# Linear attention over 64-wide heads: two-head zero-padded matmuls replaced by 64-row and 64-column tiles

## The diff under test

Scores are one matmul for each head with 64 rows and 128 columns, on the head's half of the partitions; even heads write bank 3 and odd heads bank 4, so VectorE applies the decay mask by parity. The queries are kept once (`q_feat`, one copy by ScalarE instead of two), and the memsets of `q_by_head` go. The state of a pair is stored as 128 partitions x 64, without the off-diagonal blocks: the state product is one 64x64-tile matmul per head, the update product one with 128 rows, 64 weight columns and 64 moving columns per head, and VectorE adds four 128x64 tiles for a unit instead of eight 64x64 ones. All state products of a unit come ahead of all its value products, only the first pair starts the accumulation of the bank, and the next unit's queries are turned after the last value product.

```diff
--- before.py
+++ after.py
@@ -1270,7 +1270,7 @@
         xt = [mm.sb(f"x_tile{b}", [P, P]) for b in range(B)]
         part = [mm.sb(f"q_part{n}", [P, W]) for n in range(2)]
         qr = mm.sb("qr", [P, W])
-        qbd = [mm.sb(f"q_by_head{c}", [P, HB, 2, P]) for c in range(2)]
+        qT = [mm.sb(f"q_feat{c}", [P, HB, P]) for c in range(2)]
         qd = [mm.sb(f"qd{c}", [P, HB, P]) for c in range(2)]
         k32 = mm.sb("k_fp32", [P, W])
         kf = [mm.sb(f"kf{c}", [P, HB, P]) for c in range(2)]
@@ -1278,7 +1278,7 @@
         vb = [mm.sb(f"vb{c}", [P, UH, HD]) for c in range(2)]
         wT = [mm.sb(f"wT{c}", [P, UH, P]) for c in range(2)]
         oT = [mm.sb(f"o_feat{c}", [P, HB, P]) for c in range(2)]
-        st = [mm.sb(f"att_state{b}", [P, IB, P]) for b in range(B)]
+        st = [mm.sb(f"att_state{b}", [P, IB, HD]) for b in range(B)]
         c_in = mm.sem("att_in")
         init = mm.sem("att_init")
         xt_done = mm.sem("att_xt_done")
@@ -1288,7 +1288,7 @@
         q_turned = mm.sem("q_turned")
         k32_done = mm.sem("k32_done")
         qd_done = mm.sem("qd_done")
-        qbd_done = mm.sem("q_by_head_done")
+        qT_done = mm.sem("q_feat_done")
         kf_done = mm.sem("kf_done")
         vb_done = mm.sem("vb_done")
         k_turned = mm.sem("k_turned")
@@ -1337,6 +1337,10 @@
             if not (isinstance(value, int) and value <= 0):
                 eng.wait_ge(sem, value)
 
+        def of_parity(by_head, k):
+
+            return by_head.rearrange("p (j k) t -> p k j t", k=2)[:, k]
+
         with nc.Block() as block:
             @block.sync
             def _(sp):
@@ -1345,8 +1349,6 @@
 
             @block.scalar
             def _(a):
-
-                a.wait_ge(init, 2 * B)
 
                 def step(prev, unit, nxt):
                     if nxt is not None:
@@ -1367,10 +1369,7 @@
                         a.wait_ge(k_turned, n + 1)
                         a.activation(kf[c][:].rearrange("p j t -> p (j t)"), s.bank[2][:], ACT.Copy).then_inc(kf_done, 1)
                         a.wait_ge(q_turned, n + 1)
-                        for k in range(2):
-                            rows = slice(HD * k, HD * (k + 1))
-                            a.activation(qbd[c][rows, :, k, :], s.bank[1][rows, :].rearrange("p (j t) -> p j t", t=P),
-                                         ACT.Copy).then_inc(qbd_done, 1)
+                        a.activation(qT[c][:].rearrange("p j t -> p (j t)"), s.bank[1][:], ACT.Copy).then_inc(qT_done, 1)
                     if prev is not None and prev[2] == 1:
                         i, b, c = prev
                         a.wait_ge(f_ready, tile(prev) + 1)
@@ -1398,21 +1397,19 @@
             def _(v):
                 for b in range(B):
                     v.memset(st[b][:], 0.0).then_inc(init, 1)
-                for c in range(2):
-                    v.memset(qbd[c][:], 0.0).then_inc(init, 1)
-                v.wait_ge(init, 2 * B)
+                v.wait_ge(init, B)
 
                 def step(prev, unit, nxt):
                     if unit is not None:
                         n, c = number(unit), unit[2]
 
-                        v.wait_ge(qbd_done, n * 2 + 2)
+                        v.wait_ge(qT_done, n + 1)
                         v.tensor_tensor(qd[c][:], s.bank[1][:].rearrange("p (j t) -> p j t", t=P), s.dt[:, HB * c:HB * (c + 1), :],
                                         ALU.mult).then_inc(qd_done, 1)
                         for k in range(2):
                             v.wait_ge(scored, n * 2 + (k + 1))
-                            v.tensor_tensor(wT[c][:, 4 * k:4 * (k + 1), :], s.bank[3 + k][:].rearrange("p (h t) -> p h t", t=P),
-                                            s.dd[:, UH * c + 4 * k:UH * c + 4 * (k + 1), :], ALU.mult).then_inc(w_done, 1)
+                            v.tensor_tensor(of_parity(wT[c][:], k), s.bank[3 + k][:].rearrange("p (h t) -> p h t", t=P),
+                                            of_parity(s.dd[:, UH * c:UH * (c + 1), :], k), ALU.mult).then_inc(w_done, 1)
                     if nxt is not None:
                         n, c = number(nxt), nxt[2]
                         v.wait_ge(q_ready, n + 1)
@@ -1428,13 +1425,11 @@
                         n = number(prev)
                         v.wait_ge(s_ready, n + 1)
 
-                        later(v, s_done, n * UH)
+                        later(v, s_done, n * HB)
                         for j in range(HB):
-                            for k in range(2):
-                                rows, cols = slice(HD * k, HD * (k + 1)), slice(HD * k, HD * (k + 1))
-                                block_ = st[b][rows, HB * c + j, cols]
-                                v.scalar_tensor_tensor(block_, block_, s.dt[rows, HB * c + j, P - 1:P],
-                                                       s.bank[6][rows, P * j + HD * k:P * j + HD * (k + 1)], ALU.mult, ALU.add).then_inc(s_done, 1)
+                            block_ = st[b][:, HB * c + j, :]
+                            v.scalar_tensor_tensor(block_, block_, s.dt[:, HB * c + j, P - 1:P],
+                                                   s.bank[6][:, HD * j:HD * (j + 1)], ALU.mult, ALU.add).then_inc(s_done, 1)
                     if nxt is not None:
                         i, b, c = nxt
                         v.tensor_tensor(kend[c][:], s.kt[:, bass.ds(i + b * TB, 1), W * c:W * (c + 1)].rearrange("p a (h c) -> p (a h) c", c=HD),
@@ -1444,7 +1439,7 @@
             @block.tensor
             def _(pe):
                 pe.wait_ge(c_in, 32)
-                pe.wait_ge(init, 2 * B)
+                pe.wait_ge(init, B)
 
                 def turn_queries(nxt):
                     n = number(nxt)
@@ -1457,14 +1452,16 @@
                     if unit is not None:
                         n, c = number(unit), unit[2]
                         pe.wait_ge(kf_done, n + 1)
-                        pe.wait_ge(qbd_done, n * 2 + 2)
+                        pe.wait_ge(qT_done, n + 1)
 
                         later(pe, w_done, n * 2)
                         for j in range(HB):
-                            last = pe.matmul(s.bank[3 + j // 2][:, 2 * P * (j % 2):2 * P * (j % 2 + 1)], kf[c][:, j, :],
-                                             qbd[c][:, j].rearrange("p k t -> p (k t)"), start=True, stop=True)
-                            if j % 2 == 1:
-                                last.then_inc(scored, 1)
+                            for k in range(2):
+                                rows = slice(HD * k, HD * (k + 1))
+                                last = pe.matmul(s.bank[3 + k][:, P * j:P * (j + 1)], kf[c][rows, j, :], qT[c][rows, j, :],
+                                                 start=True, stop=True)
+                                if j == HB - 1:
+                                    last.then_inc(scored, 1)
                     if nxt is not None:
                         n, c = number(nxt), nxt[2]
 
@@ -1479,6 +1476,11 @@
                         last.then_inc(k_turned, 1)
                         if unit is None:
                             turn_queries(nxt)
+                    if unit is not None:
+                        n = number(unit)
+                        pe.wait_ge(qd_done, n + 1)
+
+                        later(pe, s_done, (n - UNITS + 1) * HB)
                     if prev is not None:
                         n, c = number(prev), prev[2]
                         pe.wait_ge(oT_done, n + 1)
@@ -1491,31 +1493,28 @@
                         if c == 1:
                             last.then_inc(f_ready, 1)
                     if unit is not None:
-                        i, b, c = unit
-                        n = number(unit)
-                        pe.wait_ge(qd_done, n + 1)
-
-                        later(pe, oT_done, n)
-
-                        later(pe, s_done, (n - UNITS + 1) * UH)
+                        n, (i, b, c) = number(unit), unit
+                        for j in range(HB):
+                            for k in range(2):
+                                rows = slice(HD * k, HD * (k + 1))
+                                pe.matmul(s.bank[5][rows, P * j:P * (j + 1)], st[b][rows, HB * c + j, :], qd[c][rows, j, :],
+                                          start=j == 0, stop=False, skip_group_check=True)
                         pe.wait_ge(vb_done, n + 1)
                         pe.wait_ge(w_done, n * 2 + 2)
                         for j in range(HB):
-                            if j == HB - 1 and nxt is not None:
-
-                                turn_queries(nxt)
-                            pe.matmul(s.bank[5][:, P * j:P * (j + 1)], st[b][:, HB * c + j, :], qd[c][:, j, :], start=True, stop=False)
                             for k in range(2):
                                 last = pe.matmul(s.bank[5][HD * k:HD * (k + 1), P * j:P * (j + 1)], vb[c][:, 2 * j + k, :],
-                                                 wT[c][:, 2 * j + k, :], start=False, stop=True)
```

(11 more changed lines are left out.)

## The computation

```python
q = (x @ Wq.T).reshape(b, t, NH, HD);  k, v likewise
q = _rotary(q, cos, sin);  k = _rotary(k, cos, sin)
k = _ternary_ste(k);  v = _ternary_ste(v)          # -1, 0 or 1
beta = sigmoid(x @ Wb.T + bb)
decay = exp(where(causal, -inf, (i - j) * log_alpha[h]))
qk = einsum('bihd,bjhd->bhij', q, k)
weights = qk * decay * beta_k
out = einsum('bhij,bjhd->bihd', weights, v).reshape(b, t, INNER) @ Wo.T
```

## The kernel as it stood

| | us |
|---|---|
| time, median of 3 (lowest, highest) | 1594.08 (1591.96, 1594.79) |
| span of the profiled execution | 1589.4 |
| PE busy, whole span | 1264.8 (80%) |
| DVE busy, whole span | 1087.2 (68%) |
| ACT busy, whole span | 688.3 (43%) |
| POOL busy, whole span | 608.9 (38%) |
| TensorE's wait for the load of wo ahead of the loop's first projection | 10.8 |

### Profiler output for the unedited kernel

One profiled execution on the slowest core, in us unless ns is written; L12 is line 12 of the kernel. 1 busy time (PEld: TensorE's weight loads), 2 busy tenths in 40 slices (PEclk: granted clock), 3 DMA queues, 4 the chain that ended last, 5 costly groups with the idle time before them and its releaser, 6 DMA issues. The chain is left out here.

```text
span 1589.4 us, 22678 instructions
## 1 busy us (share of the span) xinstructions
PE 1264.8 (80%) x7986; PEld 987.6 (62%) x7986; DVE 1087.2 (68%) x1896; ACT 688.3 (43%) x1437; POOL 608.9 (38%) x347
## 2 busy tenths in 40 slices
PE   2569999999984769367769999999976878878785
PEld 1247787778773537332227777777546867777675
DVE  6855666655656422534687888887249999999996
ACT  5553333333332234438863333332344453544533
POOL 0033554333532000024301111110048989888895
PEclk9769999999996669769989999999889899889999
DMA  1000000000000020010000000001100000000000
GB/s 42 15 1 1 0 0 0 0 0 0 0 1 10 1 57 1 1 45 1 0 27 1 0 0 0 0 0 37 50 1 0 1 0 0 0 0 0 0 0 27
DMA packets 16873, 12.75 MB, mean 8 GB/s; under 512 B 3895, under 2 KB 14652, under 8 KB 16700
## 3 DMA queue, kind: packets, MB, share of 16 engines
q1 hardware_dynamic: 16828, 12.18, 2.7%
HBM read 11.12 MB, written 1.05 MB: 8 GB/s over the span
## 5 line engine op out<-in xcount | busy, mean ns | idle before, releaser
L1759 PE MATMUL bank<-diag_recip_z,selected 128*128 128x128 f32 x2048 | 272.5, 293 | 82.4 <-DVE selected L1818 80.2
L1733 POOL TENSOR_TENSOR sums<-sim 128x1024 f32<-128x1024 f32 x128 | 320.3, 2527 | 34.8 <-DVE selected L1818 34.8
L1759 PEld LDWEIGHTS bank<-diag_recip_z,selected 128*128 128x128 f32 x2048 | 256.9, 205 | 108.0 <-DVE selected L1818 98.3
L1818 DVE SCALAR_TENSOR_TENSOR selected<-sums,best,soft 128x1024 f32<-128x1024 f32 x128 | 276.8, 2191 | 4.3 <-issue 2.5
L477 POOL TENSOR_TENSOR off<-at,levels 128x512 f32<-128x512 f32 x80 | 117.4, 1485 | 201.7 <-DVE at L511 163.9
L1782 ACT ACTIVATE soft<-sums,neg_max 128x1024 f32<-128x1024 f32 x128 | 144.9, 1144 | 81.4 <-POOL sums L1733 80.5
L1392 POOL TENSOR_TENSOR vb<-v_tern,beta_k 128x512 f32 (+1 forms) x32 | 33.3, 1042 | 273.3 <-PE bank L1517 233.7
L1166 POOL TENSOR_TENSOR raw<-rope_part 128x512 f32<-128x512 f32 x32 | 42.5, 1329 | 235.5 <-DVE rope_part L1062 235.5
L642 PE MATMUL bank<-tt,off 128*128 128x128 f32 x640 | 93.7, 297 | 5.4 <-DVE tt L533 4.8
L642 PEld LDWEIGHTS bank<-tt,off 128*128 128x128 f32 x640 | 85.6, 210 | 6.9 <-issue 6.9
L579 ACT ACTIVATE rr<-bank 128x512 f32<-128x512 f32 x80 | 47.8, 597 | 95.4 <-PE bank L642 95.4
(11 more groups left out here) (364 smaller groups left out, 2659.0 us busy)
## 6 DMA issues: line engine op xcount, KB each, us to landing
w<-L_ffn_W SPq DMA_DIRECT2D x8, 256.0 KB
x<-L_attn_x SPq DMA_DIRECT2D x2, 512.0 KB, 4.6
wq_bn<-L_ffn_w_q SPq DMA_DIRECT2D x1, 1024.0 KB, 5.0
out<-pk_out SPq DMA_DIRECT2D x4, 256.0 KB, 2.3
wk<-L_attn_WkT SPq DMA_DIRECT2D x1, 512.0 KB, 3.9
wv<-L_attn_WvT SPq DMA_DIRECT2D x1, 512.0 KB, 4.9
wq<-L_attn_WqT SPq DMA_DIRECT2D x1, 512.0 KB, 3.4
wo<-L_attn_WoT SPq DMA_DIRECT2D x1, 512.0 KB, 4.8
```

Of the source, the lines that this page charges most:

```text
L1733: g.tensor_tensor(sums[h % RING][:], bc(sim[u][:, h, :], 2, NK), bc(sim[u][:, PH + h, :], 1, NK), ALU.add).then_inc(sums_done, 1)
L1759: last = pe.matmul(ct[j // 4][:, P * (j % 4):P * (j % 4 + 1)], sel[h % RING][:, P * j:P * (j + 1)], diag[u][:, h, :], start=h == 0 and j % ...
L1818: v.scalar_tensor_tensor(sel[r][:], sums[r][:].rearrange("p i j -> p (i j)"), best[u][:, h, PK - 1:PK], soft[r][:], ALU.is_ge, ALU.mult).t ...
```

## Forecast, written ahead of the run

The prediction took TensorE to bound the attention loop (266.84 of 270 us busy). Terms of minus 0.85, minus 0.34, minus 0.2 and plus 0.15 gave minus 1.24 us a unit, times 32 about minus 40: 1554 us, range 1536 to 1577.

## Measured

Run time went down by 3.3%.

The changed kernel takes 1542.22 us, median of 4 runs (1541.3 to 1543.08), against 1594.43 us (1591.96 to 1598.03) for the kernel before. The ratio is 0.9674, 95% interval 0.9658 to 0.9689: 52 us faster. The profiled execution took 1541.3 us, its span is 1539.5 us.

A forecast was written before the change was run, and what follows sets the result against it.

The forecast's parts named there:

- put each at 0.17 us: Attention loop on TensorE: missing 0.35 us per pair of heads ascribed to two changes of tile shape, about 0.17 each.
- The prediction's way to the slower side: Scores and diagonal state products: row tiles don't overlap, 0.47 us a unit lost, 1609 us; slower given 0.06.
- minus 1.24 us: One unit of the attention loop: sum of all predicted terms, times 32 units about minus 40 us.
- minus 0.85: Scores: 16 instructions of 128 columns on overlapping row tiles need 0.88 us instead of 1.73 a unit.
- the count of six against eight: TensorE's unit: six changes of tile shape instead of eight, minus 0.34 us.
- minus 0.2 for the updates: State updates on TensorE: half the columns but twice the instructions, minus 0.2 us a unit.
- plus 0.15 for the wait for the copy: Next scores wait some 0.15 us for the query copy, as the query turn now stands right before the state updates.
- 1554: Whole kernel: predicted time in us, range 1536 to 1577; faster given 0.91, same 0.03, slower 0.06.
- the dropped memsets bring nothing: Ahead of the loop: the dropped memsets lie beside the 10.8 us wait for wo, so no gain.
- VectorE doesn't stop this: Attention loop: eight state additions become four, VectorE's unit falls from 6.8 to 5.6 us, below TensorE's 7.1.

## Afterwards

### Why the prediction was right, and where its sizes were off

**Main cause.** TensorE bounded the attention loop of the kernel before: 266.84 of 270 us busy. The change shortens its work in each of 32 units: from 8.39 to 7.03 us in the mean of 30 of them, 41 of the 50 us between the two profiled spans. Two effects on TensorE make it, fewer changes of tile shape and row tiles that run side by side, and two reliefs on the other engines let it through. What each is worth is read from the changed kernel with that part undone:

- Fewer changes of tile shape. A unit had eight and has six; the prediction put each at 0.17 us, from starts of a pair that advanced 0.79 us where its instructions need 0.44. With the state and value products put back pair by pair on the new tiles, six more changes cost 0.90 us a unit, 0.15 each, and 31 us of time (1573.57 against 1542.22). The Trainium skill says in "TensorEngine Tiling (Array Packing)", Key Properties, that changing the tiling mode drains the engine. The trace agrees, with 0.15 us for a change.
- Row tiles side by side. The scores take 1.09 instead of 1.73 us from start to start. With the same 16 instructions ordered so that neighbours share a row tile they take 1.64, and the kernel 1560.14 us: the alternating order is worth 18 us. The prediction's way to the slower side, that row tiles don't overlap, is refuted: alternating, two instructions end every 0.11 us, where neighbours on one row tile end one.
- Half as many additions on VectorE. With the 128x128 state put back, the additions last 2.46 instead of 0.85 us, the state updates wait 0.84 us a unit for them, and the kernel takes 1576.37 us: 34 us.
- One copy of the queries. With the copy split in two the wait ahead of the scores grows from 0.26 to 0.68 us, and the kernel takes 1558.99 us: 17 us.

These prices sum to 100 us and not to 52, because three of them name largely the same gain. The order and the compact state only pay together. Four kernels with row-tile scores and one copy show it:

| us | 128x128 state | compact state |
|---|---|---|
| state and value products pair by pair | 1575.91 | 1573.57 |
| all state products first | 1576.37 | 1542.22 |

(The upper left kernel has the old place of the query turn too, ahead of the last pair.) With the 128x128 state VectorE's additions set the unit at 7.98 us in either order, so the order has nothing to shorten; with the compact state and the old order TensorE itself needs 7.95. So the 52 us are 18 for row-tile scores with one copy, put alone on the kernel before, and 34 for order and compact state on top. The 17 us of the single copy lie within these 34, for a second copy costs only in the new order: the kernel before waited for its copies once in the loop, 1.39 us. With zero-padded scores and two copies, order and compact state brought only 16 us (1578.34).

**The sum for a unit.** The prediction said minus 1.24 us; the two typical units of the traces show minus 1.29 (8.35 to 7.06), and the means of 30 units minus 1.37, since six units of the kernel before took some 8.49 us and six of the changed one 6.91. That 1.24 came so near is in part luck: its terms missed by 0.14 and 0.11 us one way and by 0.27 the other.

- Scores: it said minus 0.85, and put the one more change of shape (0.17) into the count of six against eight, so minus 0.68 for scores and query projection. Measured: 2.59 to 2.05, minus 0.54. The stream itself came as predicted, 8 pairs of instructions 0.11 us apart; the change of shape behind them cost more, 0.21 us ahead of the projection's start and 0.10 within the projection (0.86 to 0.96).
- State products, value products and turn of the queries: by its terms four changes of shape fewer here, minus 0.68. Measured: 3.44 to 2.63, minus 0.81, of which 0.10 is given back in the output projection ahead, 0.99 instead of 0.89. Net of that it is 0.71 us, and the term held.
- State updates: it said minus 0.2 for the updates, plus 0.17 for the change of shape behind them and plus 0.15 for the wait for the copy, plus 0.12 in all. Measured: minus 0.04 with a wait of 0.26, which was undersized by 0.11. So without the wait the updates and the change are 0.30 shorter, where it had 0.03. Sixteen instructions of 64 columns follow at (0.69 - 0.23) / 15 = 0.031 us, with 0.23 the time of one; minus 0.2 from 8 x 0.11 would have them at 0.043. This is the term that was most undersized.

**The 12 us between 1554 and 1542.** The prediction multiplied one steady unit by 32, minus 39.7 us. The 32 units gave 46.9: 40.95 in the 30 from the second to the last scores, 2.84 in the first unit and 3.10 from the last scores to the next phase. The first unit gained 1.5 us more than a later one because its score group ran at nearly the full clock, 1.22 us, where that of before ran at 0.50 of it, 3.75 us. That is chance as far as the runs show: the changed kernel with only its scores reordered is the same program up to there and ran its first scores at 0.50. The last gained more because VectorE's last additions ended the loop of the kernel before, at 1106.77, 1.29 us after ScalarE's last copy, and now end ahead of that copy.

Ahead of the loop the prediction said the dropped memsets bring nothing, and that held. The first projection started 0.39 us earlier, but in both traces it waited for the load of wo, which was issued 0.32 us earlier and landed in 4.7 instead of 4.8 us; the tile that ScalarE makes only after the memsets was ready at 827.84, ahead of the projection's start at 828.25. With the zero-padded scores and their memsets put back, the wait for wo was 10.44 us, no longer than the 10.51 without them. The first scores came 1.45 us earlier: 0.39 by that, 0.61 by the copy that is gone, and 0.45 because the turn of the queries ran at the full clock, 0.66 instead of 1.11 us. That is chance again: the changed kernel with only its scores reordered took 1.11 too.

The phases behind the loop, which the change doesn't touch, were 1.56 us shorter in this trace (minus 2.02, plus 0.46). Their first 32 products took 3.84 us at the full clock instead of 5.38 at 0.71 of it; with the scores alone changed they took 3.84 too. The last 2 us are the spread of the runs: the medians differ by 52.2, the profiled executions by 49.9.

**"VectorE doesn't stop this"** was true, but its reason wasn't. The prediction compared sums of busy time, 5.6 us a unit against TensorE's 7.1. By the same measure the changed kernel with the 128x128 state put back should not have been stopped either: VectorE is busy 161.75 of 190 us there, 6.8 us of a unit of 7.98, and TensorE waits all the same. What counts is the chain inside a unit: scores, decay of the weights, rotation, additions, and only then the state updates that need the bank. In the kernel before that chain ended just before TensorE came to the updates (953.50 and 953.62 us), and in six of 30 units it ended too late. First the additions of a usual unit, then one of the six:

```profile
951.05 2.45 DVE L1436 SCALAR_TENSOR_TENSOR att_state<-att_state,decay_t,bank 64x64 f32<-64x64 f32 x8
```

```profile
942.75 2.46 DVE L1436 SCALAR_TENSOR_TENSOR att_state<-att_state,decay_t,bank 64x64 f32<-64x64 f32 x8
...
944.76 0.44 PE L1509 MATMUL bank<-wT,vb 128*64 128x128 f32 x4
...
945.26 0.97 PEld L1517 LDWEIGHTS bank<-vb,k_end 128*128 128x128 f32 x8 [0.31 <-DVE att_state L1436]
945.27 1.16 PE L1517 MATMUL bank<-vb,k_end 128*128 128x128 f32 x8
```

The additions end at 945.21, and the updates follow the value group after 0.51 us instead of 0.37: these are the units of 8.49 us. So VectorE already touched the path at a busy share of 81%. The compact state moved the end of its chain to 0.88 us ahead of the updates (923.76 and 924.64); the order alone did not.

**Open.** The order alone, with zero-padded scores and two copies, wasn't run; with row-tile scores and one copy it brought nothing while the 128x128 state stayed. Whether two instructions run side by side because their row tiles differ or because their banks do was not separated for the scores; the state products overlap in one bank, but on tiles that differ in rows and columns. What makes the scores start 0.24 us after the copy's end in most units and 0.10 in six of them stays open too.

### What to carry to other kernels

When small tiles of TensorE alternate, count the changes of shape and the order of neighbours, not only columns: here a change cost 0.15 us, as much as nearly three instructions that run side by side, and two row tiles overlapped throughout only when neighbouring matmuls alternated between them. Before taking time off a bound engine, follow the chain of every buffer it waits for and see at what time in the unit it ends; an engine that is 85% busy can be the next limit with no slack at all. Price parts of a change together: here the new order and the compact state brought 0 and 2 us each alone and 34 together.

### What the runs showed of the hardware that was not expected

- A change between 64x64 and 128x64 tiles cost 0.15 us, about as much as the 0.17 us read for changes between 128x128 and 128x64.
- Two row tiles side by side ended two instructions of 128 columns every 0.11 us, where neighbours on one row tile and one bank ended one every 0.11: a factor of 2, as for two column tiles. With all even heads ahead of all odd ones three pairs still overlapped around the step from one tile to the other, and the group took 1.64 us from start to start instead of 1.09.
- The addition of 128x64 elements took 275 ns and that of 64x64 elements 279 ns on VectorE: using all partitions was free, and four instructions did the work of eight.
